# Attention: where a pair's output products and their additions stand among the next pair's scores

## What was changed

TensorE computes products 0 to 3 of pair i-1 between the two halves of the scores of pair i, and products 4 to 7 behind the second half. VectorE's additions are divided in the same way around the second less_maximum. ScalarE takes the exponent of unit 0 ahead of the copy of unit 1. Pair 7, where the sequence changes, keeps the old order, so 14 pairs are touched: 1, 8 and 9 (local) and 2 to 6 and 10 to 15 (sorted).

```diff
@@ ScalarE
             read_scores(i, 0)
-            read_scores(i, 1)
-            exponent(i, 0)
+            if switches(i):
+                read_scores(i, 1)
+                exponent(i, 0)
+            else:
+                exponent(i, 0)
+                read_scores(i, 1)
@@ TensorE
             scores(i, 0)
+            if i and not switches(i):
+                out(i - 1, 0, 4)
             scores(i, 1)
             if switches(i):
                 out(i - 1, 0, 4)
                 forward_next(3)
                 out(i - 1, 4, 8)
             elif i:
-                out(i - 1)
+                out(i - 1, 4, 8)
@@ VectorE
             less_maximum(i, 0)
             if i:
-                add_out(i - 1, 0, 8)
+                add_out(i - 1, 0, 8 if switches(i) else 4)
             less_maximum(i, 1)
+            if i and not switches(i):
+                add_out(i - 1, 4, 8)
```

## What the kernel has to compute

```python
q, k, v = heads(x @ w_q), heads(x @ w_k), heads(x @ w_v)
# local heads: each bucket of 16 positions looks at itself and both neighbours
attn = softmax(where(pad, neg, blq @ look_around(blk).T)); local_out = attn @ look_around(blv)
# sorted heads: each bucket looks at itself and at a mixture of all buckets
R = softmax(relu(concat(bq.sum(2), bk.sum(2)) @ sort_w))
bk2, bv2 = concat(R @ bk, bk), concat(R @ bv, bv)
sink_out = softmax(bq @ bk2.T * dh ** -0.5) @ bv2
h = h + concat(local_out, sink_out) @ w_out + b_out
```

## Where the time went without the edit

| | |
|---|---|
| time, median of 3 runs (lowest to highest) | 2989.02 us (2982.32 to 2991.78) |
| the profiled execution: its time, its span | 2993.5 us, 2991.8 us |
| granted TensorE clock, mean of the span | 0.954 |
| TensorE matmul busy | 2748.5 us, 92% |
| VectorE busy | 1919.9 us, 64% |
| ScalarE busy | 1477.5 us, 49% |
| output products, first of their three matmuls, mean | 453 ns (L1234 from a_att_hi) |
| projections, first of their three matmuls, mean | 401 ns (L1234 from a_y_hi) |

### Its profile

How to read it: one execution, slowest core, us unless ns; L and a number is a source line. 1 busy time by engine, 2 the same in 40 slices (tenths; PEclk the granted TensorE clock), 3 DMA queues, 4 the chain that set the end, 5 groups by cost and what they waited for, 6 DMA issues and landing times. The chain is left out here.

```text
span 2991.8 us, 54574 instructions
## 1 busy us (share of the span) xinstructions
PE 2748.5 (92%) x21122; PEld 2382.5 (80%) x21122; DVE 1919.9 (64%) x3116; ACT 1477.5 (49%) x2446; POOL 614.6 (21%) x524
## 2 busy tenths in 40 slices
PE   4899999999999999985789987889896999999997
PEld 4788888888888888875678767677786888899997
DVE  3577777777777777774755756955656443445452
ACT  1565556556556655554345454344453333454542
POOL 5011111111111111111100100110102153144543
PEclk8999999999999999996989999999996799999998
DMA  7200000000000000000423222323232121233431
GB/s 162 65 11 11 11 7 11 11 11 11 11 11 7 11 11 11 11 0 18 121 86 99 81 81 91 82 86 114 66 116 74 43 47 35 41 96 93 94 90 26
DMA packets 137935, 154.16 MB, mean 52 GB/s; under 512 B 10871, under 2 KB 113246, under 8 KB 134200
## 3 DMA queue, kind: packets, MB, share of 16 engines
q1 hardware_dynamic: 115232, 128.97, 14.1%
q0 software_dynamic: 16560, 16.89, 4.0%
q10 hardware_dynamic: 5992, 6.12, 0.6%
HBM read 99.52 MB, written 57.70 MB: 53 GB/s over the span
## 5 line engine op out<-in xcount | busy, mean ns | idle before, releaser
L309 ACT ACTIVATE t_h<-t_ps_h,t_b 128x512 f32<-128x512 f32 x384 | 266.0, 693 | 473.2 <-issue 389.9
L584 DVE TENSOR_TENSOR t_h_lo<-t_h,t_h_hi 128x512 fp32r<-128x512 f32 x384 | 265.9, 692 | 137.2 <-ACT t_h_hi L310 136.3
L423 PE MATMUL t_ps_h<-t_a_hi,t_w_hi 128*128 128x512 f32 x768 | 313.8, 409 | 12.8 <-ACT t_h_hi L310 11.1
L424 PE MATMUL t_ps_h<-t_a_hi,t_w_lo 128*128 128x512 f32 x768 | 301.2, 392 | 0.0
L436 PE MATMUL t_ps_y<-t_h_hi,t_w_hi 128*128 128x512 f32 x768 | 300.0, 391 | 0.0
L437 PE MATMUL t_ps_y<-t_h_hi,t_w_lo 128*128 128x512 f32 x768 | 299.2, 390 | 0.0
L310 ACT ACTIVATE t_h_hi<-t_ps_h,t_b 128x512 fp32r<-128x512 f32 x384 | 264.4, 688 | 0.0
L2049 PE MATMUL e_ps<-e_f_hi,e_w_hi 128*128 (+2 forms) x704 | 251.6, 357 | 0.0
L2051 PE MATMUL e_ps<-e_f_hi,e_w_lo 128*128 (+2 forms) x704 | 249.0, 354 | 0.0
L2050 PE MATMUL e_ps<-e_f_lo,e_w_hi 128*128 (+2 forms) x704 | 249.0, 354 | 0.0
L428 PE MATMUL t_ps_h<-t_a_lo,t_w_hi 128*128 128x512 f32 x768 | 237.4, 390 | 0.0
(11 more groups left out here) (291 smaller groups left out, 6694.6 us busy)
## 6 DMA issues: line engine op xcount, KB each, us to landing
e_w_stage<-in_we SPq DMA_DIRECT2D x64, 384.0 KB, 3.1
a_v_by_tile<-a_own_rows SPq DMA_DIRECT2D x40, 512.0 KB, 5.7
a_own_rows<-a_v_two SPq DMA_DIRECT2D x16, 1024.0 KB, 6.8
t_w_stage<-in_wf SPq DMA_DIRECT2D x56, 256.0 KB, 2.6
a_mixed_rows<-a_k_bk SPq DMA_DIRECT2D x12, 1024.0 KB, 4.8
a_v_by_tile<-a_mixed_rows SPq DMA_DIRECT2D x24, 512.0 KB, 7.8
rows_for<-t_fill ACTq DMA_DIRECT2D x5, 910.0 KB
e_xr<-rows_for SPq DMA_DIRECT2D x7, 650.0 KB
```

The costliest lines, as they stand in the source:

```text
L309: act.activation(h32[:, m % 2, :], ps_h[:, m % 2, :], ACT.Relu, bias=b1[:, l, m:m + 1])
L423: pe.matmul(ps_h[:, m % 2, :], w1(w_hi, par, kc, m), a_hi[:, b, kc, :], start=(kc == 0), stop=False)
L424: pe.matmul(ps_h[:, m % 2, :], w1(w_lo, par, kc, m), a_hi[:, b, kc, :], start=False, stop=False)
L584: dve.tensor_tensor(h_lo[:, m, :], h32[:, m % 2, :], h_hi[:, m, :].bitcast(F32), ALU.subtract).then_inc(h_lo_ready, 1)
```

## Timing with the edit

Run time went down by 0.53%.

The kernel with the change takes 2971.07 us (median of 5 runs, 2969.91 to 2973.8). The kernel before, run beside it, takes 2989.02 us (5 runs, 2982.32 to 2993.72). The ratio is 0.9947 with a 95% interval of 0.9932 to 0.9962, so the change saves 11 to 20 us. The profiled execution took 2971.07 us, its span 2969.3 us.

A forecast was written before the change was run, and what follows sets the result against it. Attention was held by TensorE working pair after pair and standing still at each pair's start; eleven sorted pairs at 2.2 us (24 us) plus three local at some 0.7 us save 26 us, giving 2963 us, range 2945 to 2981.

The forecast's parts named there:

- TensorE waits between the halves and the products fill it: Attention, pair start: TensorE waits 0.23 us for low parts and 1.79 us for issue; 12 output matmuls go there.
- VectorE's additions must be divided to use its idle time: Attention, pair start: VectorE idles 2.00 us before the first addition; the change puts four additions where it waits.
- TensorE's work in that stretch is 9.3 to 10.5 us without waits: First half's end to projection, 13.0 us: second scores 2.9 us, products 5.6 to 6.8, bucket sums 0.8.
- VectorE's order allows the projection 3.0 us earlier: Two maximum steps of 2.45 us, four additions of 0.7 us and a fifth free the projection's bank at about 1655.8.
- ScalarE's exponent fits into a gap: Sorted pair in attention: ScalarE's exponent was claimed to fit into a gap; no size given.
- The gain goes through to the next pair and to the end: Sorting follows, the next pair, 44.4 us after, comes up to 3 us earlier, and later stages keep the 26 us.
- Eleven sorted pairs at 2.2 us and three local pairs at 0.7 us, 26 us in all: Attention's saving: 24 us from eleven sorted pairs, some 0.7 us from each local pair, where VectorE is nearly full.
- The products might run at the lower clock: Output products in a sorted pair: a reason, with part of the issue gap staying, for taking 2.2 us, not 3.
- A halt of instructions in a new place, and slower: Instruction supply halts TensorE between halves, late second scores delay VectorE about 1 us a pair: 3003 us; slower 0.04.

## Afterwards

### Why the prediction was right, and where its size was off

The main cause, stated outright: in the kernel before, TensorE stood still around the second half of a sorted pair's scores, and the change puts four ready output products there. With TensorE's order alone the kernel took 2961.58 us instead of 2985.23 us (ratio 0.9921, 0.9908 to 0.9934), which is the whole gain and more. With VectorE's and ScalarE's new order alone it took 2991.0 us (ratio 1.002, 1.0008 to 1.0031). The gain is not standing still alone: in the profiled executions the eleven touched sorted pairs lost 24.7 us, of which 16.9 us are idle time of TensorE and 7.8 us a shorter time for the same matmuls, whose clock stood at 1.2 GHz for 37.4 us instead of 64.8.

*TensorE waits between the halves and the products fill it.* Right. Over attention TensorE's waits for issue (for nothing that the profile shows) fell from 29.1 to 9.1 us, and the scores' wait for low parts from 2.4 us to none. In the sorted pair that the prediction read, the stretch from the first half's end to the projection fell from 13.03 to 10.49 us.

*VectorE's additions must be divided to use its idle time.* This was implied and is wrong. With TensorE's order alone, VectorE's eight additions run in one piece of 5.50 us right behind the first maximum. The idle 2.00 us ahead of them went because the products came earlier, not because the additions were divided.

*TensorE's work in that stretch is 9.3 to 10.5 us without waits.* Right: 10.49 us with 0.78 us of waiting in it, and 9.52 us, without a wait, with TensorE's order alone.

*VectorE's order allows the projection 3.0 us earlier.* Nearly: 2.54 us. From the start of the first maximum to the end of the fifth addition the prediction counted 8.4 us. The fifth addition began 8.52 us after that start (1639.00 to 1647.52) and ends about 0.7 us later. The first subtraction took 1.90 us, not the 1.22 us of the second, and four additions took 3.13 us. The trace of before had shown that the first subtraction is the longer one, and the prediction's 2.45 us for each maximum step passes over it:

```profile
1648.62 2.36 DVE L1556 TENSOR_TENSOR a_scratch<-a_scratch,a_s_small 128x1024 f32<-128x1024 f32 x1
```

So VectorE, which has the second maximum ahead of the fifth addition, set the start of the projection, and the projection waited 0.78 us for it. In the whole change these waits are 5.1 us in 8 pairs; with TensorE's order alone there are none. By the kernels with one part alone, VectorE's and ScalarE's part, which the prediction took to help, costs about 6 us of the gain (+5.8 us alone, 23.6 us saved without it against 17.95 us). Putting only VectorE's additions back removed the waits, but its ratio, 0.9932 (0.9914 to 0.9949), can't be told from 0.9937 (0.9921 to 0.9953) with only ScalarE put back. The waits are shown to be VectorE's; their price in time is not settled closer than that.

*ScalarE's exponent fits into a gap.* Right in the pair read: VectorE did not wait for ScalarE from the first maximum to the first half's sum.

*The gain goes through to the next pair and to the end.* Right: the next pair came 2.59 us earlier by its first low part, with 2.5 us won at the start, and from the last pair's first low part to the end of the kernel it is 726.9 us before and 726.5 us after.

*Eleven sorted pairs at 2.2 us and three local pairs at 0.7 us, 26 us in all.* This is the mis-sized term: the whole change saved 18 us. In the two profiled executions the eleven pairs fell from 584.7 to 560.0 us, 2.2 us each, as forecast, and the three local pairs by 1.7 us together; but the profiled execution before took 2993.5 us, 4.5 us over the median of its kernel, and the untouched pair 7 took 2.2 us longer in the one after. By medians the whole is 18 us (11 to 20 by the interval), which is 1.6 us a sorted pair if it is all put there. TensorE's order alone, at 23.6 us, comes close to the forecast; what is short of it is about what VectorE's and ScalarE's order takes back. The pair that was read, with 2.0 us of waits, did not stand for all, and that the mean came out at 2.2 us is in part luck: pair 2 had a single issue wait of 4.21 us and gave 6.42 us, with its granted clock up from 0.87 to 0.94, pair 3 with 1.03 us gave 0.10 us, and pairs 14 and 15, which had no issue wait, gave -0.58 and 0.07 us.

*The products might run at the lower clock.* They did not in the pair read: the granted clock of its stretch went from 0.87 to 1.00. The prediction had the clock as a risk, and it was a part of the gain: of the 2.54 us, 1.30 us are the same work in 9.71 us of TensorE's time instead of 11.01. Before, the clock fell to 1.2 GHz behind TensorE's 1.79 us of standing still. It did not fall in every such place: pairs 3 and 5, with issue waits of 1.03 and 1.64 us, kept 1.00.

*A halt of instructions in a new place, and slower.* It did not come: of the issue waits in the touched sorted pairs 3.8 us are left, all in pairs that had longer ones before. With 12 long matmuls added between the halves and nothing moved, the issue waits of the touched sorted pairs fell from 23.8 to 7.4 us, and 31 us of added work cost 16 us. That shows that work between the halves absorbs these waits.

### What to carry to other kernels

Look for the places where an engine waits for nothing that the profile shows: long matmuls that are ready can stand between long runs of small ones, and here about half of their time was free (16 us more for 31 us of added work). When a consumer's order is changed along with a producer's, test each alone, since the producer's move may already take away the consumer's idle time and the consumer's move may put new work ahead of what the next stage needs. And count a wait in every repetition before multiplying one of them: 0 to 4.7 us here in eleven pairs with the same list of work.

### What the runs showed of the hardware

128 small matmuls, each with its own weight load, pass in 2.94 us, 23 ns for a matmul and its load, and in or behind some runs of them TensorE stands still for 1.0 to 4.7 us without a releaser. In the page of the kernel before, the instruction queue q8 moved 115 packets, 1.88 MB in all:

```profile
q8 instruction: 115, 1.88, 0.3%
```

That is 16 KB a packet on average. The Trainium skill's page "Runtime: NRT & Kernel Launch", section "Instruction fetch mechanics", says that an engine's instructions are fetched in blocks of 16 KiB, 256 instructions, and that the fetch is hidden since instructions are issued more slowly than they are fetched. The packet size agrees. That the fetch is hidden does not hold here.

The view gives these waits no releaser, but the trace records when each packet of q8 landed. From 1500 to 2280 us, 75 of them landed in the kernel before; at 256 instructions each that is 19200, and TensorE ran 18864 matmuls and weight loads and 263 other instructions in that time, so q8 is TensorE's own. In the kernel before, each of the ten issue waits in the touched sorted pairs ended 1.33 to 1.66 us after a packet had landed. Over all seven kernels it is the same for each of 41 such waits, 1.26 to 1.71 us, while packets land some 10 us apart on average. In none of the seven did two of them land less than 3.3 us apart between 1400 and 2280 us, and 256 instructions of the scores pass in 2.94 us. So by their timing these are waits for instructions, which the small matmuls use up faster than they came, and slower instructions between them let the supply catch up.

Two things stay open: the second issue wait of pair 7 ended 2.3 to 5.4 us after a packet, which fits no such pattern, and why pairs 14 and 15 have no issue wait.
